# A graph network's edge sum goes back to PSUM, ScalarE copies it, and the leaky relu reads both

### What is the reference?

```python
e_in = e_feat @ We + be + (x[src] @ Ws + bs) + (x[dst] @ Wd + bd)
e_emb = lrelu(e_in @ T1 + tb1) @ T2 + tb2          # lrelu slope 0.2
message = segment_sum(e_emb, dst, num_segments=n)
h = x @ Wpd + bpd + (message @ Wpe + bpe)
h = lrelu(h) @ P1 + pb1
h = lrelu(h) @ P2 + pb2
out = layernorm(x + (lrelu(h) @ P3 + pb3))
```

### What does the change do?

The add writes back into its PSUM bank, ps_h. ScalarE copies the bank to h_copy in SBUF, and the leaky relu, now a function of its own that VectorE runs after the sums of the group before, takes the maximum of 0.2 times ps_h and h_copy. TensorE's next product into the bank waits for the relu instead of the add. ScalarE has the copy behind the copy of the next group's turned one-hots.

```diff
--- before.py
+++ after.py
@@ -103,7 +103,7 @@
         ohsum = sb("ohsum", [P, GROUPS, WIN])
         lhs = sb("lhs", [P, GROUPS, GROUP])
         rhs = sb("rhs", [P, GROUPS, P])
-        h_pre = sb("h_pre", [P, GROUP])
+        h_copy = sb("h_copy", [P, GROUP])
         h_sb = sb("h_sb", [P, 2, GROUP])
         acc = sb("acc", [P, 2, SPAN])
 
@@ -148,7 +148,8 @@
         x_turned, x_copied = sem("x_turned"), sem("x_copied")
         span_ready, win_mm, win_ready = sem("span_ready"), sem("win_mm"), sem("win_ready")
         oh_ready, oh_turned, oht_ready, ohsum_ready = sem("oh_ready"), sem("oh_turned"), sem("oht_ready"), sem("ohsum_ready")
-        pre_done, pre_added, h_ready = sem("pre_done"), sem("pre_added"), sem("h_ready")
+        pre_done, pre_added, pre_copied, h_ready = (
+            sem("pre_done"), sem("pre_added"), sem("pre_copied"), sem("h_ready"))
         seg_done, acc_added, acc_moved = sem("seg_done"), sem("acc_added"), sem("acc_moved")
         slab_ready, last_added = sem("slab_ready"), sem("last_added")
 
@@ -379,7 +380,7 @@
                 pe.wait_ge(oht_ready, n + 1)
                 pe.wait_ge(win_ready, i + 1)
                 pe.wait_ge(e_in[g // 2], (i + 1) * 16)
-                wait(pe, pre_added, n - 1)
+                wait(pe, h_ready, n - 1)
                 x_rows = isinstance(i, int) and i == 0
                 if x_rows:
                     pe.wait_ge(x_copied, g + 1)
@@ -544,6 +545,13 @@
                 wait(act, pre_done, n - GROUPS + 1)
                 act.activation(lhs[0:WIN, g, :], ps_t[0:WIN, OHT + g % 2, :], ACT.Copy).then_inc(oht_ready, 1)
 
+            def copy_pre(i, g):
+
+                n = i * GROUPS + g
+                act.wait_ge(pre_added, n + 1)
+                wait(act, h_ready, n)
+                act.activation(h_copy[:, :], ps_h[:, g % 2, :], ACT.Copy).then_inc(pre_copied, 1)
+
             def copy_turned(g):
 
                 act.wait_ge(x_turned, g + 1)
@@ -587,6 +595,10 @@
                         if g == GROUPS - 1:
                             copy_windows(i + 1)
                         copy_one_hots(*after(i, g))
+                    if g >= 1:
+                        copy_pre(i, g - 1)
+                    elif k >= 1:
+                        copy_pre(i - 1, GROUPS - 1)
                     if g == 2 and not last:
                         copy_span(i + 1)
                     if g == 0 and k >= 2:
@@ -626,6 +638,7 @@
             copy_xslab(0, LAST, TAIL, 1)
             deviation(STEPS - 2)
             layer_out(STEPS - 1, 0, END)
+            copy_pre(STEPS - 1, GROUPS - 1)
             store(STEPS - 2, (STEPS - 2) * SLAB)
             layer_out(STEPS - 1, 1, END)
             layer_out(STEPS - 1, 2, END)
@@ -702,17 +715,20 @@
                 n = i * GROUPS + g
                 dve.wait_ge(pre_done, n + 1)
                 dve.wait_ge(gathered[g], (i + 1) * (16 * TILES))
-                wait(dve, h_ready, n)
                 if isinstance(i, int) and i == 0:
 
-                    dve.tensor_tensor(h_pre[:, :].rearrange("p (j f) -> p j f", j=TILES),
-                                      ps_h[:, g % 2, :].rearrange("p (j f) -> p j f", j=TILES),
+                    rows = ps_h[:, g % 2, :].rearrange("p (j f) -> p j f", j=TILES)
+                    dve.tensor_tensor(rows, rows,
                                       c_rows[:, None, :].to_broadcast([P, TILES, P]), ALU.add).then_inc(pre_added, 1)
                 else:
-                    dve.tensor_tensor(h_pre[:, :], ps_h[:, g % 2, :], xg[:, g, :], ALU.add).then_inc(pre_added, 1)
-                dve.wait_ge(pre_added, n + 1)
+                    dve.tensor_tensor(ps_h[:, g % 2, :], ps_h[:, g % 2, :], xg[:, g, :], ALU.add).then_inc(pre_added, 1)
+
+            def leak(i, g):
+
+                n = i * GROUPS + g
+                dve.wait_ge(pre_copied, n + 1)
                 wait(dve, seg_done, n - 1)
-                dve.scalar_tensor_tensor(out=h_sb[:, g % 2, :], in0=h_pre[:, :], scalar=SLOPE, in1=h_pre[:, :],
+                dve.scalar_tensor_tensor(out=h_sb[:, g % 2, :], in0=ps_h[:, g % 2, :], scalar=SLOPE, in1=h_copy[:, :],
                                          op0=ALU.mult, op1=ALU.max).then_inc(h_ready, 1)
 
             def add_sums(i, g, moves):
@@ -781,6 +797,10 @@
                         add_sums(i, g - 2, i)
                     elif k >= 1:
                         add_sums(i - 1, g + GROUPS - 2, i - 1)
+                    if g >= 1:
+                        leak(i, g - 1)
+                    elif k >= 1:
+                        leak(i - 1, GROUPS - 1)
 
 
             dve.wait_ge(b_in, 48)
@@ -813,6 +833,7 @@
             statistics(STEPS - 2)
             hidden(STEPS - 1, GROUPS - 1)
             normalize(STEPS - 2)
+            leak(STEPS - 1, GROUPS - 1)
             add_sums(STEPS - 1, GROUPS - 1, STEPS - 1)
             last_layer_out(0)
             last_layer_out(1)
```

### Where does the old version spend its time?

The page is one execution under the profiler, slowest core; times in us unless marked ns, Lnnn a source line. Parts: engine busy times, 40 slices in busy tenths (PEclk is TensorE's granted clock), DMA queues, the critical chain, the costliest instruction groups (busy, mean ns, idle before and its releaser), DMA issues. The chain is left out here.

```text
span 584.9 us, 10576 instructions
## 1 busy us (share of the span) xinstructions
PE 435.0 (74%) x2990; PEld 404.8 (69%) x2990; DVE 358.9 (61%) x815; ACT 162.0 (28%) x426; POOL 432.3 (74%) x424
## 2 busy tenths in 40 slices
PE   5898786777766786886786678777677697677673
PEld 5887776676766785876675578767667586677572
DVE  3698566665665666657656656666566566665632
ACT  0334232332232232222223222233232323223220
POOL 6777777777777777777777777777777777777730
PEclk9999789978888978787888996888997978798865
DMA  7622222222222222222222222222222222222210
GB/s 233 154 71 62 64 69 63 68 63 62 68 62 61 68 63 68 66 59 72 59 63 70 60 60 71 63 68 63 63 68 63 63 68 63 62 67 64 60 31 10
DMA packets 33128, 40.24 MB, mean 69 GB/s; under 512 B 15881, under 2 KB 22618, under 8 KB 33114
## 3 DMA queue, kind: packets, MB, share of 16 engines
q0 software_dynamic: 13312, 27.29, 19.5%
q1 hardware_dynamic: 15680, 10.46, 6.0%
q10 hardware_dynamic: 4122, 2.31, 1.4%
HBM read 36.77 MB, written 3.25 MB: 68 GB/s over the span
## 5 line engine op out<-in xcount | busy, mean ns | idle before, releaser
L268 POOL DMA_INDIRECT xg<-table_src,idx x400 | 414.9, 1037 | 121.9 <-issue 121.6
L400 PE MATMUL ps_m<-oh,h_sb 128*128 128x96 f32 x832 | 130.7, 307 | 130.0 <-DVE acc L727 129.5
L400 PEld LDWEIGHTS ps_m<-oh,h_sb 128*128 128x128 f32 x832 | 115.3, 215 | 149.3 <-issue 103.9
L712 DVE TENSOR_TENSOR h_pre<-ps_h,xg 128x512 f32<-128x512 f32 x100 | 69.1, 691 | 176.4 <-DMA xg<-table_src,idx 173.3
L388 PE MATMUL ps_h<-rhs,lhs 128*128 128x128 f32 x832 | 139.2, 319 | 1.5 <-ACT xgt L551 1.1
L388 PEld LDWEIGHTS ps_h<-rhs,lhs 128*128 128x128 f32 x832 | 126.3, 231 | 2.6 <-issue 1.7
L545 ACT ACTIVATE lhs<-ps_t 96x512 f32<-96x512 f32 x104 | 61.4, 590 | 219.9 <-PE ps_t L364 219.8
L697 DVE TENSOR_REDUCE ohsum<-oh 128x96 f32<-128x384 f32 x104 | 85.5, 822 | 3.6
L715 DVE SCALAR_TENSOR_TENSOR h_sb<-h_pre 128x512 f32<-128x512 f32 x104 | 71.9, 692 | 5.5
L364 PE MATMUL ps_t<-ident,oh 128*96 128x128 f32 x416 | 72.7, 305 | 0.0
L692 DVE TENSOR_TENSOR oh<-iota_f,rel 128x384 f32<-128x384 f32 x104 | 57.1, 549 | 0.0
(11 more groups left out here) (102 smaller groups left out, 336.6 us busy)
## 6 DMA issues: line engine op xcount, KB each, us to landing
lhs<-in_eT SPq DMA_DIRECT2D x52, 128.0 KB, 2.8
xg<-table_src,idx POOLq DMA_INDIRECT x400
table_src<-tab SPq DMA_DIRECT2D x6, 256.0 KB
out_rows<-y_sb ACTq DMA_DIRECT2D x25, 60.0 KB
xt_sb<-in_xT SPq DMA_DIRECT2D x2, 512.0 KB, 8.1
idx<-in_srcT SPq DMA_DIRECT2D x52, 4.0 KB
xt_sb<-in_xT SPq DMA_DIRECT2D x1, 525.5 KB, 5.1
w_sb<-in_weights ACTq DMA_DIRECT2D x1, 448.0 KB, 7.2
```

The source lines that it names most:

```text
L268: pool.indirect_dma_start(out=xg[:, g, j * P:(j + 1) * P], out_offset=None, in_=table[:, :], in_offset=bass.IndirectOffsetOnAxis(ap=idx[:, ...
L400: mm = pe.matmul(ps_m[:, 0:WIN], h_sb[:, g % 2, j * P:(j + 1) * P], oh[:, g, j, :], start=(j == 0), stop=(j == TILES - 1))
L712: dve.tensor_tensor(h_pre[:, :], ps_h[:, g % 2, :], xg[:, g, :], ALU.add).then_inc(pre_added, 1)
```

### How long did it take before?

| what | value |
|---|---|
| time, median of 3 | 586.51 us |
| span of the profiled execution | 584.9 us |
| busy PE / PEld (weight loads) | 435.0 / 404.8 us |
| busy DVE / ACT / POOL | 358.9 / 162.0 / 432.3 us |
| granted TensorE clock, 60 to 300 us and 300 to 540 us | 0.85, 0.87 |
| weight loads of the edge product (L388) | 126.3 us busy, 104 groups |
| VectorE's add (L712) waiting for gathered rows | 173.3 us of its 176.4 idle |
| segment sum (L400) waiting for VectorE | 129.5 us of its 130.0 idle |

### Did it help?

Run time went up by 11.3%.

The changed kernel takes 653.6 us (median of 4 runs, 648.79 to 660.12) against 586.44. The ratio is 1.113, 95% interval 1.1081 to 1.1179; it leaves out the longest of the four executions (660.12 us), which lies 1.7% above the shortest and is the one that was profiled. The time lies above the stated range.

What follows compares the result with a forecast made beforehand. The prediction took a new loop through TensorE, ScalarE and VectorE as the bound: 20.4 us plus 1.6 for the clock, 22.0 an iteration, 0.7 over the gathers; 17 us in 25 iterations plus 0.7 at the end gave 604 us, range 583 to 630.

Steps and rivals of the forecast that it cites:

- the loop closes and slows the kernel: TensorE, ScalarE, VectorE: segment sum, edge product, transposes, both copies, relu, hand-over form a new loop, about 4.5 us a group; slower 0.70.
- The loop at full clock: TensorE's path: 18.0 us for four groups plus window products and layers, 20.4 us an iteration, just under the gathers.
- The clock's share: TensorE's products at a granted clock of 0.85 to 0.87: up to 2.4 us an iteration more, taken as 1.6.
- the window products: On TensorE's path: eight products, an estimated 0.9 us, as the eight edge products take.
- the last layer: On TensorE's path: adds 1.06 us to the iteration.
- another layer: On TensorE's path: adds half as much as the last layer's 1.06 us.
- The pace of the gathers: GpSimd: sixteen gathers an iteration, 1.04 us mean plus about 0.30 of issue, about 21.3 us, set the pace before.
- 0.7 us by 25 iterations: The iteration's forecast excess: 22.0 us is 0.7 over the gathers, 17 us in 25 iterations.
- The strongest case against slower: Clock stays up, loop hides below the gathers, relu stops stretching gathers: 581 us; faster was given 0.18, same 0.12.

### Why the direction was right and the size wrong

**The main cause.** ScalarE runs in program order, and the change puts the copy that the relu needs behind the copy of the next turned one-hots, which TensorE can only feed after the edge product. TensorE in turn has the segment sum, which needs the relu, ahead of the next edge product. Segment sum, edge product, turn, one-hot copy, new copy, relu, segment sum is a closed loop, and every group goes round it once. With the two copies swapped on ScalarE, all else kept, the kernel took 578.72 us against 653.6; with the order kept but the copy's result used by nothing, 590.34 us (one run). Either end of the loop cut is enough. In the changed kernel's trace the new copy starts at 308.99 us, 0.50 us behind the one-hot copy, though the add that it reads had ended at 306.49 (305.80 and 0.69 long). The Trainium skill, "PSUM — Partial Sum Buffer", section "Engine vs sequencer instructions", calls ScalarE's queue strictly first in, first out; the trace agrees: the copy, its input 2.5 us old, did not pass the one in front.

**That the loop closes and slows the kernel: right.** The prediction named it from the order of instructions, and the relu's wait for the copy, 247.7 us in all in the changed kernel, fell to 22.7 with the copies swapped.

**The loop at full clock, forecast at 20.4 us an iteration: right.** With TensorE's wait filled by extra products the granted clock was 1.00 and an iteration took 20.60 to 20.61 us. Its parts came out too, and not the sum alone: a group without other work between took 4.44 us there from one segment sum to the next (302.23 to 306.67 us), 4.5 forecast, and the window products lengthened the path by 0.88 us, the last layer by 1.05 and another layer by 0.45. (The forecast's own terms add up to 20.5, not 20.4.)

**The clock's share, forecast at 1.6 us an iteration: wrong, it is about 3.** This is the step that failed most: the term of the sum for what TensorE's low clock costs in the loop. An iteration took 23.8 us in the profiled execution against 20.6 at full clock, 3.2 us more; the executions nearest the median, spans 6 to 7 us shorter, put it at about 2.9. The prediction had up to 2.4 us at the clock of the kernel before, and took a third off it in the hope that shorter gaps would keep the clock up. The clock went the other way: over 100 to 540 us it was 0.80 against 0.86 before. TensorE's gaps did not get shorter: ahead of the segment sums its weight loads waited 194.0 us in all, 149.3 in the kernel before. And where a gap before absorbed a slow product, now each slow product lengthened the loop and with it the run. The weight loads of the three products (segment sum, edge product, turn) give the size of it: 325.2 us in the changed kernel, 257.2 with the wait filled, 68.0 us less, where the spans differ by 67.4. The four executions of the changed kernel line up in the same way: spans of 658.3, 652.5, 651.1 and 646.9 us at mean clocks of 0.801, 0.821, 0.821 and 0.836. With the wait filled the kernel took 591.48 us, 62 us under the changed one; without the low clock the loop, at 20.6 us, would have been shorter than the gathers' 21.4.

**The pace of the gathers, forecast at 21.3 us an iteration: right while they set it.** The kernel before took 21.4 us. Its low clock cost nothing that shows: with the same extra products there the clock rose from 0.86 to 0.95 and the ratio of times was 0.999 (0.9964 to 1.0017).

**The start was left out: wrong.** The prediction multiplied 0.7 us by 25 iterations. But the kernel before is not at the gathers' pace at first: it begins behind them and catches up, with one iteration of 12.38 us, in which the add waits for no gathered rows. A loop that cannot run faster than 20.6 us cannot catch up: that iteration took 22.99 us, and the one before ended 5.5 us later. Together 16.1 us of the 73.4 between the two profiled executions; the other 57.2 are the 2.4 us that each further iteration is longer. The forecast, 17 us for 25 iterations, was short by both. Of the some 50 us between the forecast time and the measured one, an estimate from these figures gives the clock's term some 31 (1.3 us in each of 24 iterations) and the start some 15.

**The strongest case against slower, 581 us with no loop in the way: what it said of the relu was right, its condition was not met.** It held that the clock would stay up, the loop stay hidden below the gathers, and the relu, with one SBUF input fewer, stop stretching them. With the two copies swapped the gathers took 1013 ns mean in place of 1037 and the kernel 578.72 us, 1.3% faster than the kernel before. The gain of the change is real and was buried under the loop. Most of it comes from the relu's inputs. In the kernel before (timeline: start us, us, engine, line, operation):

```profile
548.13 0.69 DVE L715 SCALAR_TENSOR_TENSOR h_sb<-h_pre 128x512 f32<-128x512 f32 x1
548.33 1.38 POOL L268 DMA_INDIRECT xg<-table_src,idx  x1 [0.30 <-issue]
...
550.01 1.01 POOL L268 DMA_INDIRECT xg<-table_src,idx  x1 [0.30 <-issue]
```

The gather that starts at 548.33, inside the relu with both inputs in SBUF, takes 1.38 us; the next one takes 1.01. Of the 89 gathers that start inside the relu there, 58 took 1.05 us or more; of the 64 in the changed kernel, where one of its inputs lies in PSUM, one did, and of the 54 in the kernel whose copy nothing used, where the relu read SBUF twice again, 53 did. Of all 416 gathers 104 took 1.05 us or more in the kernel before, 11 in the changed one. The 400 from the table take 405.3 us with the copies swapped, 414.9 in the kernel before and 417.5 with the copy unused; the times of the first and the last, 578.7 and 590.3 us (one run), lie about as far apart as their gathers. Not all is the relu's: of the 11.2 us by which the gathers of the kernel before exceed 1.01 us each, 7.0 fall on those that start inside it, most of the rest on those that start inside the comparison that builds the one-hots or the last step of the layer norm. The Trainium skill, "SBUF — State Buffer", section "Who interferes with whom", says that a VectorE instruction with two SBUF inputs contends with a GpSimd instruction that reads SBUF, and one with at most one SBUF input, outside VectorE's two-port modes, does not. The traces agree for the relu in both its forms, and for the add, with one input in PSUM: none of the 33 gathers that start inside it in the kernel before took more than 1.02 us.

### What carries over to other kernels?

Before an instruction goes into an engine's fixed order, follow it round: if something ahead of it waits for an engine whose next work waits for its result, the two form a loop, and where the loop is longer than what set the pace before, its length, not the busy time of any engine, is the new pace. Here ScalarE was busy 31% of the time, and the order of two of its copies was worth 75 us. When TensorE joins the path that sets the pace, price its work at the clock that it gets there, with its waits in place, and not at full clock or at a hoped-for part of it; and count the start apart, where the old kernel may have caught up faster than the new one can.

### What did the hardware show that was not expected?

- A longer wait in the loop cost more than itself: with the copy doubled, 51 us of copies came with 36 us more in the weight loads of the same three products (361.5 against 325.2 us), though the mean granted clock from 100 to 540 us stayed at 0.80.
- 16 extra float32 products of 128x128 an iteration, useless in themselves, made the changed kernel 62 us faster (653.6 to 591.5) with a granted clock of 1.00, 2.4 GHz, from 100 to 540 us in place of 0.80.
- A relu with two SBUF inputs stretches the gathers that start inside it, in the kernel before by up to 0.37 us each and 7 us in all. Of the 58 stretched ones there 50 end 0.87 to 0.89 us behind the relu's end, whenever in it they began, as if the rest of the gather could run only once the relu was over. In a kernel that GpSimd paces this goes into the time: all gathers from the table together fell by 9.6 us with one input in PSUM and the loop cut, and the kernel by 8.
